# Lag attention's second part moved into the block and buffers of its first part, and two PSUM banks used in turn in the fixed-point attention

## The edit

In the fixed-point attention, outputs and turned values (and the projection) swap banks 6 and 7 from unit to unit, and the waits follow: the outputs of a unit no longer wait until those of the unit before are moved; the turned values wait for that in their place. In the lag attention `windows_out` has no block and no buffers of its own now: it becomes the tail of the `windows` block, its buffers lie in the ring `U` of the first part (free once the last logits are summed, `k.bonded`), and the last group's `to_positions`, `centre`, `exponential`, `normaliser` and store are put among its first units. The three small tables are made within `windows`, behind the normalisation. The rest of `windows_out` is as before, with other semaphores.

```diff
--- before.py
+++ after.py
@@ -373,7 +373,18 @@
         ZN = sb("a0_proj_negative", [128, 2, GT])
         ZB = sb("a0_proj_bias", [128, 2, KC])
         lin = [k.PS[:, 0:2], k.PS[:, 2:4]]
-        ST, PV, misc = k.PS[:, 4:6], k.ps[6], k.ps[7]
+        ST = k.PS[:, 4:6]
+
+
+        def outputs_bank(u):
+            return k.ps[6 + u % 2]
+
+        def values_bank(u):
+            return k.ps[7 - u % 2]
+
+        def projections_bank(v):
+            return k.ps[7 - v % 2]
+
         minus_magic, minus_half, minus_half8 = k.EPS[:, 2:3], k.EPS[:, 3:4], k.EPS[:, 4:5]
 
         def pairs_of(v):
@@ -460,6 +471,8 @@
 
             def turn_values(v, projections):
                 p, s = v // GS, v % GS
+                if v >= 3:
+                    pe.wait_ge(k.out_moved, v - 2)
                 if s == 0:
                     pe.wait_ge(k.v_rounded, 2 * (p + 1))
                 if v >= 1:
@@ -467,29 +480,32 @@
                 if projections:
                     pe.wait_ge(k.biased, projections)
                 for j in range(4):
-                    mm = nc.tensor.transpose(misc[0:S, j * 128:(j + 1) * 128], VT[:, p % 2, j, s * S:(s + 1) * S], k.IDENT[:, :])
+                    mm = nc.tensor.transpose(values_bank(v)[0:S, j * 128:(j + 1) * 128], VT[:, p % 2, j, s * S:(s + 1) * S], k.IDENT[:, :])
                 mm.then_inc(k.turned, 1)
 
-            def weigh(v):
+            def weigh(v, projections):
                 s = v % GS
                 pe.wait_ge(k.copied, v + 1)
-                pe.wait_ge(k.values, v + 1)
-                if v >= 1:
-                    pe.wait_ge(k.out_moved, v)
+                pe.wait_ge(k.values, min(v + 2, UNITS))
+                if v >= 2:
+                    pe.wait_ge(k.out_moved, v - 1)
+                if projections:
+                    pe.wait_ge(k.biased, projections)
                 for j in range(4):
                     for r in range(2):
                         a, b = j * 128 + r * 64, r * GT + j * S
-                        mm = nc.tensor.matmul(PV[r * 64:r * 64 + 64, j * S:(j + 1) * S], V[:, s, a:a + 64],
+                        mm = nc.tensor.matmul(outputs_bank(v)[r * 64:r * 64 + 64, j * S:(j + 1) * S], V[:, s, a:a + 64],
                                               PT[:, v % 2, b:b + S], start=True, stop=True)
                 mm.then_inc(k.weighted, 1)
 
-            def project(g, m, turned):
+            def project(g, m, turned, v):
                 pe.wait_ge(k.out_done, 8 * (g + 1))
+                pe.wait_ge(k.out_moved, min(v - 4, UNITS))
                 pe.wait_ge(k.values, turned)
                 if g + m:
                     pe.wait_ge(k.biased, KC * g + m)
                 for j in range(8):
-                    mm = nc.tensor.matmul(misc[:, 0:GT], k.WPROJ[:, j, m * 128:(m + 1) * 128], OT[:, g % 2, j, :],
+                    mm = nc.tensor.matmul(projections_bank(v)[:, 0:GT], k.WPROJ[:, j, m * 128:(m + 1) * 128], OT[:, g % 2, j, :],
                                           start=(j == 0), stop=(j == 7))
                 mm.then_inc(k.projected, 1)
 
@@ -504,7 +520,7 @@
                 for n, r in todo[:2]:
                     half(n, r)
                 if unit(v - 4):
-                    weigh(v - 4)
+                    weigh(v - 4, projections)
                 if unit(v - 2):
                     turn_values(v - 2, projections)
                     turned += 1
@@ -513,7 +529,7 @@
                 for n, r in todo[2:]:
                     half(n, r)
                 if projection_of(v):
-                    project(*projection_of(v), turned)
+                    project(*projection_of(v), turned, v)
                     projections += 1
 
         @block.scalar
...
@@ -1785,6 +1801,186 @@
+def windows_out(nc, k, skewed, room, free):
+    PAD = S + LAGS - 1
+    RING = 4
+    SLOTS = range(-2, UNITS + 8)
...
+    V32, at = part(0, (RING, HEADS, 32))
+    WD, at = part(at, (RING, KC, S * 8))
+    WH, at = part(at, (2, KC, 8, S))
+    PT, at = part(at, (2, 2 * GT))
+    OT, at = part(at, (2, KC, GT), 128)
+    Tr, PV, val, proj = [k.PS[:, 0:2], k.PS[:, 2:4]], k.ps[4:6], k.ps[6], k.ps[7]
...
+    def gpsimd(pool):
+        pool.wait_ge(k.bonded, free)
+        nc.gpsimd.memset(V32[:, :, :, :], 0.0).then_inc(k.padded, 1)
+
+    def sync(sp, store):
+        sp.wait_ge(k.loaded, 16 * (B - GS))
+        sp.wait_ge(k.bonded, free)
+        for b in range(B):
+            if b == RING + 2:
+                store(NG - 1)
+            if b == B - GS:
+                sp.wait_ge(k.loaded, 16 * B)
+            if b >= RING:
+                sp.wait_ge(k.multiplied, b - RING + 1)
+            sp.dma_start(WD[:, b % RING], skewed[b].rearrange("(m x) -> m x", m=KC)[:, 0:S * PAD * 8]
+                         .rearrange("m (t c) -> t m c", c=PAD * 8)[:, :, (LAGS - 1) * 8:]).then_inc(k.arrived[b % RING], 16)
+
+    def tensor(pe, to_positions):
...
+        for v in SLOTS:
+            if v == -2:
+                pe.wait_ge(k.signed, 2 * NG)
+            if v % 2 == 0 and unit(v + 2):
+                values(v // 2 + 1)
+            if unit(v):
+                turn(v)
+            if v in (-2, 0):
+                to_positions(NG - 1, v + 2)
+                to_positions(NG - 1, v + 3)
+            if v == 2:
+                pe.wait_ge(k.shifted, B)
+            if unit(v - 2):
+                weigh(v - 2)
+            if projection_of(v):
+                project(*projection_of(v))
+
+    def scalar(act, exponential):
+        act.wait_ge(k.bonded, free)
+        for v in SLOTS:
+            if v == 2:
+                exponential(NG - 1)
+            if unit(v):
+                act.wait_ge(k.turned, v + 1)
+                if v >= 2:
+                    act.wait_ge(k.weighted, v - 1)
+                nc.scalar.activation(PT[:, v % 2].rearrange("p (r c) -> p r c", r=2), Tr[v % 2][0:S, :, 0:GT],
+                                     ACT.Copy).then_inc(k.copied, 1)
...
+    def vector(dve, centre, normaliser):
...
+        def normalise(b):
+            wd = WD[:, b % RING].rearrange("p m (c h) -> p m h c", h=8)
+            total = k.RSUM[:, b, :].rearrange("p (m h) -> p m h", m=KC)
+            dve.wait_ge(k.inverted, b // GS + 1)
+            dve.wait_ge(k.arrived[b % RING], 16 * (b // RING + 1))
+            if b >= 2:
+                dve.wait_ge(k.turned, 2 * (b - 2) + 2)
+            for m in range(KC):
+                done = nc.vector.tensor_tensor(WH[:, b % 2, m], wd[:, m], total[:, m].unsqueeze(2).to_broadcast([S, 8, S]), ALU.mult)
+            done.then_inc(k.multiplied, 1)
+
+        dve.wait_ge(k.bonded, free)
+        dve.wait_ge(k.padded, 1)
+        for v in SLOTS:
+            b = v // 2 + 1
+            if v % 2 == 0 and b < B:
+                dve.wait_ge(k.summed, b + 1)
+                if b >= RING:
+                    dve.wait_ge(k.weighted, 2 * (b - RING) + 2)
+                v32 = V32[:, b % RING].rearrange("p (a e) w -> p a e w", e=2)
+                for e in range(2):
+                    done = nc.vector.tensor_tensor(v32[:, :, e, DH3 * e:DH3 * e + DH3], pairs(val[0:S, 0:D])[:, :, e, :],
+                                                   pairs(k.A2VB[:, :])[:, :, e, :], ALU.add)
+                done.then_inc(k.values, 1)
+                normalise(b)
+                if b < 2:
+                    centre(NG - 1, 2 * b)
+                    centre(NG - 1, 2 * b + 1)
+                if b == 3:
+                    normaliser(NG - 1)
...
+    out.tensor, out.scalar, out.gpsimd, out.vector, out.sync = tensor, scalar, gpsimd, vector, sync
+    return out
@@ -1833,11 +2029,14 @@
         def pool_adds_before(n):
             return sum(i < n for i in ON_POOL)
 
+        later = windows_out(nc, k, skewed, U[:, :, :, :, :].rearrange("p a b c d -> p (a b c d)"), QUADS * NG)
         block = st.enter_context(nc.Block())
 
         @block.tensor
         def _(pe):
             norm.tensor(pe)
+            pe.wait_ge(k.a2_w, 16 * k.a2_loads)
+            nc.tensor.matmul(k.ps[0][:, 0:LAGS], k.WPOS[:, :], k.REL[:, :], start=True, stop=True).then_inc(k.routed, 1)
             def disp(x):
 
                 norm.before(pe, max((x + 1) * GT, 3 * FT + 1))
@@ -1934,6 +2133,8 @@
             strain(0, 1)
             damage(0)
             pe.wait_ge(k.offset, 3)
+            pe.wait_ge(k.indexed, 1)
+            pe.wait_ge(k.lifted, 2)
             for g in range(NG):
                 x = g + 1
                 more = x < NG
@@ -1969,13 +2170,16 @@
                 opened(1)
                 for j in range(4, QUADS):
                     quad(g, j)
-            for s in range(GS):
-                to_positions(NG - 1, s)
+            later.tensor(pe, to_positions)
 
         @block.scalar
         def _(act):
             norm.scalar(act)
             norm.done(act)
+            act.wait_ge(k.a2_w, 16 * k.a2_loads)
+            nc.scalar.mul(k.A2W["nstrain"], k.A2W["strain"], -1.0).then_inc(k.lifted, 1)
```

(181 more changed lines are left out.)

## The program it belongs to

```python
def _L0_attn_ref(x, w_qkv, w_proj, b_proj):          # 16 heads of 64
    q, k, v = (make_fxp(tohd(q)), make_fxp(tohd(k)), make_fxp(tohd(v)))
    dots = make_fxp(jnp.einsum('bhnd,bhmd->bhnm', q, k) * scale)
    attn = make_fxp(jax.nn.softmax(dots, axis=-1))
    out = make_fxp(jnp.einsum('bhnm,bhmd->bhnd', attn, v))
    ...
    out = make_fxp(jnp.einsum('bne,de->bnd', out, w_proj) + b_proj)

def _L2_attn_ref(x, ...):                            # 16 heads of 16, delta = 32
    disp = (x @ w_disp + b_disp).reshape(Bx, Tx, NH, BD).transpose(0, 2, 1, 3)
    val = (x @ w_val + b_val).reshape(Bx, Tx, NH, HS).transpose(0, 2, 1, 3)
    ...
    bond_act = gelu(strain @ w_strain + b_strain + state[:, :, :, None, :] @ w_state_i + state_win @ w_state_j + rel_emb @ w_pos)
    bond_logits = (bond_act @ w_bond_out)[..., 0] + b_bond_out[0]
    damage_act = gelu(strain @ w_damage + b_damage)
    damage = jax.nn.sigmoid((damage_act @ w_damage_out)[..., 0] + b_damage_out[0])
    logits = bond_logits - damage * 10.0
    weights = jax.nn.softmax(logits, axis=-1)
    out = jnp.einsum('bntd,bntde->bnte', weights, val_win)
    return out.transpose(0, 2, 1, 3).reshape(Bx, Tx, Cx) @ w_cproj + b_cproj
```

## The kernel as it stood

| | |
|---|---|
| time, median of 3 runs | 2467.01 us (2463.93 to 2473.69) |
| profiled execution, its time | 2469.91 us |
| its span | 2468.1 us |
| TensorE matmul busy | 2147.1 us (87%) |
| VectorE busy | 1639.0 us (66%) |
| ScalarE busy | 1246.6 us (51%) |
| GpSimd busy | 682.4 us (28%) |

### Profiler output for the unedited kernel

The page is one execution under the profiler, slowest core; times in us unless marked ns, Lnnn a source line. Parts: engine busy times, 40 slices in busy tenths (PEclk is TensorE's granted clock), DMA queues, the critical chain, the costliest instruction groups (busy, mean ns, idle before and its releaser), DMA issues. The chain is left out here.

```text
span 2468.1 us, 47739 instructions
## 1 busy us (share of the span) xinstructions
PE 2147.1 (87%) x18803; PEld 1608.4 (65%) x18803; DVE 1639.0 (66%) x3113; ACT 1246.6 (51%) x2358; POOL 682.4 (28%) x532
## 2 busy tenths in 40 slices
PE   8999999789799999968999677777599997899866
PEld 6777787644488888748898355555476543677545
DVE  1778778489766666652222489999777865799732
ACT  2777777454355554522222378888433412455433
POOL 0787867300000000003332111010100000688434
PEclk9999999799899999879999699898688998899778
DMA  6000000082000000046887200000121000000067
GB/s 225 4 2 2 2 1 2 1 236 64 1 2 1 1 2 1 1 160 245 302 309 265 72 1 12 17 10 18 47 71 45 2 3 1 1 2 2 1 210 252
DMA packets 58632, 160.13 MB, mean 65 GB/s; under 512 B 9274, under 2 KB 37180, under 8 KB 52780
## 3 DMA queue, kind: packets, MB, share of 16 engines
q1 hardware_dynamic: 52268, 140.30, 17.4%
q0 software_dynamic: 6144, 16.79, 1.9%
HBM read 124.98 MB, written 32.08 MB: 64 GB/s over the span
## 5 line engine op out<-in xcount | busy, mean ns | idle before, releaser
L186 POOL TENSOR_TENSOR normed_x<-ln_centred,ln_rstd 128x832 f32<-128x832 f32 x27 | 52.9, 1962 | 1017.4 <-ACT ln_rstd L179 1017.2
L2023 ACT ACTIVATE w_inner<-w_inner 128x1040 f32<-128x1040 f32 (+31 forms) x256 | 207.2, 868 | 8.0 <-DVE w_inner L2105 4.2
L339 PE MATMUL banks<-normed_x,weights_a 128*128 128x260 f32 x768 | 209.4, 399 | 0.0
L430 PE MATMUL banks<-normed_x,weights_a 128*128 128x260 f32 x768 | 197.3, 395 | 0.0
L1912 PE MATMUL banks<-w_inner,attn_logit_weights 128*32 128x260 f32 (+25 forms) x2048 | 130.5, 387 | 62.6 <-ACT w_inner L2023 62.5
L2100 DVE SCALAR_TENSOR_TENSOR w_inner<-w_as,pos_term,w_bs 128x520 f32<-128x520 f32 (+31 forms) x256 | 158.8, 628 | 30.0 <-ACT w_bs L1993 17.5
L1702 DVE TENSOR_TENSOR tile_buffers<-tile_act,banks 128x128 f32<-128x128 f32 x160 | 46.1, 288 | 184.1 <-ACT tile_act L1546 184.1
L1912 PEld LDWEIGHTS banks<-w_inner,attn_logit_weights 128*32 128x32 f32 x2048 | 94.5, 125 | 90.9 <-ACT w_inner L2023 78.8
L430 PEld LDWEIGHTS banks<-normed_x,weights_a 128*128 128x128 f32 x768 | 136.6, 190 | 19.6 <-DVE a_moved L638 0.2
L339 PEld LDWEIGHTS banks<-normed_x,weights_a 128*128 128x128 f32 x768 | 133.7, 192 | 16.7 <-issue 0.2
L1472 PE MATMUL banks<-tile_buffers,weights_b 128*128 128x128 f32 x992 | 133.7, 283 | 9.9 <-DMA weights_b<-in_experts 7.6
(11 more groups left out here) (369 smaller groups left out, 5392.6 us busy)
## 6 DMA issues: line engine op xcount, KB each, us to landing
weights_b<-in_experts SPq DMA_DIRECT2D x27, 1536.0 KB, 8.1
weights_more<-in_experts SPq DMA_DIRECT2D x13, 1536.0 KB, 8.1
skewed_weights<-weights_b SPq DMA_DIRECT2D x8, 1576.2 KB
weights_b<-in_experts SPq DMA_DIRECT2D x16, 641.0 KB, 5.8
wo_weights<-skewed_weights SPq DMA_DIRECT2D x32, 264.1 KB
patches<-in_patches SPq DMA_DIRECT2D x8, 768.0 KB, 9.3
weights_a<-in_attn_wqkv SPq DMA_DIRECT2D x2, 3072.0 KB, 11.5
moe_shared<-expert_rows SPq DMA_DIRECT2D x12, 512.0 KB, 6.3
```

What stands on the lines that cost most here:

```text
L186: nc.gpsimd.tensor_tensor(dst[:, :, cols[t]], XC[:, t], RB[:, t % 2].unsqueeze(1).to_broadcast([128, KC, FT]), ALU.mult).then_inc(n.normed, 1)
L339: mm = nc.tensor.matmul(bank[:, 0:GT], k.WQKV[:, c, at:at + 128], k.XN[:, c, g * GT:(g + 1) * GT], start=(c == 0), stop=(c == KC - 1))
L430: mm = nc.tensor.matmul(lin[n % 2][:, r, 0:GT], k.WQKV[:, c, at:at + 128], k.XN[:, c, g * GT:(g + 1) * GT], start=(c == 0), stop=(c == KC ...
L2023: nc.scalar.activation(inner, inner, ACT.Gelu).then_inc(k.gelu0, 1)
```

## Timing with the edit

The edit saved 0.73% of the run time.

The changed kernel took 2449.41 us (median of 5 runs, 2441.36 to 2453.37) against 2467.01 us before (5 runs, 2462.79 to 2473.69): ratio 0.9927, 95% interval 0.9897 to 0.9956, some 18 us less. Medians and ratios leave out the executions in which the chip was in its slower state.

The account below looks back on a forecast made before the run. TensorE was taken to bound the fixed-point attention, a chain of small steps through all engines the lag attention's seam. Attention 3.5 + tables 2.5 + seam 12.5 + clock 2 = 20.5 us, 2467.0 to 2446.5 us, range 2435 to 2458.

Parts of the forecast that it names:

- The seam: Lag attention, behind the last logits: loads start at once and turned weights come earlier; 12.5 us, plus 2 us of clock.
- the shorter chain: Lag attention behind the last logits: last group's chain and a barrier no longer delay turned weights; 12 to 13 of 15 us.
- the clock: TensorE behind the last logits: half clock probably comes as before; 2 us counted as mean share of a possible 10.3 us.
- The start of the chain: Lag attention: loads start with the last logits' end at 1760.3, first turned weights at about 1766.5 instead of 1781.3.
- The holes of several microseconds: TensorE behind the last logits: gaps of several microseconds still remain, so the half clock probably comes as before.
- The fixed-point attention: Outputs stop waiting for VectorE's move of the unit before, but turned values wait some 0.6 us later; 3 to 4 us saved.
- The sum of waits: Fixed-point attention: outputs' waits for VectorE's move of the unit before, worth 7.8 us in all.
- The small tables: Gap of 4.15 us ahead of the normalisation: one barrier stays, tables fall where ScalarE and VectorE wait anyway; 2.5 us saved.
- The rival that would have made it no faster: Last-group steps stall the pipeline, half clock costs 10 us, attention waits cost TensorE; about 2470 us; within 0.5% 0.11, slower 0.03.

Follow-up runs that it names:

- the attention's part alone: Kernel before with only the fixed-point attention's change (two banks in turn, waits moved), lag attention as before: 2458.03 us against 2465.1, ratio 0.9981.
- the lag attention's part: Changed kernel with the fixed-point attention function of before, so only the lag attention is changed: 2454.03 us against 2465.1, ratio 0.9966.

## Looking back

### Why the forecast was right in its sum and wrong in its parts

The forecast was 2446.5 us, 20.5 us less than before, in a range of 2435 to 2458; measured were 2449.4 us, about 18 less, and about 16 less in twelve more runs. **The main cause is the seam of the lag attention**: from the last logits to the closing barrier it took 143.1 to 143.6 us in three traces of the old form and 129.0 to 129.1 in three of the new one.

*The seam: the forecast was 12 to 13 us by the shorter chain and 2 by the clock; 14.3 us came, by another split.* The start of the chain was read rightly: the first weights are turned 6.0 us behind the last logits instead of 20.9. But with the last group's steps ahead of the images in the same block, without the barrier and with early loads, the seam took 139.9 us, only 3 to 4 less than before. The other 10.9 us come from the mixing: the last group's steps no longer stand ahead of the first image, whose weights are turned 10.9 us earlier, and from there to the seventh image it takes the same 30 us in all forms (30.2, 30.2 and 30.5). It stays the same because two effects cancel. Against it, VectorE does 9 us of centring and normalising among the images. For it, the clock: in the old form it fell 3.0 us behind the logits and stayed at 0.50 for 47.8 us (images 5.0 us apart, against 2.8 at full clock); in the new one it was half for 6.8 us and for 13.6 us and full for 10.3 us between. TensorE was busy for 8.0 us of that full spell, work that at half clock would have taken some 14 (an estimate from 5.0 and 2.8). So the clock gave about 6 us, where the forecast counted 2, and the chain some 8, where it counted 12 to 13: two terms of the seam were mis-sized, and that they cancel is luck. The holes of several microseconds that were expected in TensorE's new seam are 2.4 us at most, against 8.7 in the old one. The Trainium skill, TensorE: Matmul & The Clock Gate, section "HAM oscillation — how this bites in real kernels", tells that bursts of matmuls with waits between them come to run at the lower clock; the trace agrees in that everything behind the idle 8.7 us ran at 0.50, but the clock had fallen 3.2 us before that idle time began. Keeping TensorE busy in the new seam with nine matmuls that nothing reads took off only one more microsecond of it (128.0), so its holes are not all of the reason. (That kernel's median, 2441.9 us, was 7 us below the changed one's; 2.6 us of it lie in the stage behind the seam, which had the half clock for 10.7 us and not 20.)

*The fixed-point attention: forecast 3 to 4 us; the stretch fell by 9.5 (means of four and three traces), and some 5 of it came back behind it.* This is the step that failed. The sum of waits was read up to 440 us only (7.8 us), but the attention ran to 496, and in its last units, which have no feature work to fill a wait, stood half of them (8.1 us in 5 waits): 15.8 us in 21 waits over the whole stretch. And the wait was taken to come back ahead of the turned values; there it is 2.8 us in 2 waits of the matmuls, and 4.7 us in 9 of the weight loads. 8 units took 48.8 us instead of 49.4, and from the twelfth projection to the last it took 73 instead of 78. With the banks in turn and the old wait kept, 8 units took 49.7, the stretch 447.1, and nothing was gained, so it is the wait and not the banks alone. The Trainium skill, Perfetto Trace Analysis, section "Matmuls", advises independent groups of matmuls to rotate through PSUM banks so that the evacuation of one overlaps the next; these traces agree only once the wait has moved too.

What the forecast didn't have is what is given back: the FFN behind the attention took 156.6 to 156.8 us in four traces with the new attention, 153.3 to 153.4 in three with the old one, as it starts at a granted clock of 0.51 in its first 10 us and not 0.83. The whole difference arises there: the 151st matmul of the FFN starts 25.7 to 26.0 us behind the barrier instead of 22.5. In three of the four the softmax attention took some 417.4 us (414.2 in the fourth), where the old ones have 414.3 to 415.0. (The kernel with the old wait in the new banks has an FFN of 156.9 too, and gained nothing.) So about 5 of the 9.5 us are lost again, and the attention's part alone was timed at a ratio of 0.9981 (0.9961 to 1.0001), 4.7 us. What is left is close to the forecast's 3 to 4 us, but by luck: the gain was mis-sized, and its loss behind it wasn't foreseen.

*The small tables: forecast 2.5 us; the gap ahead of the normalisation fell from 4.15 to 1.60 us,* 2.55 less.

*The rival that would have made it no faster* wanted the last group's steps to stall the images, the half clock to last longer and the attention's waits to cost TensorE. The half clock lasted 20 us instead of 48, the seventh image's weights were turned 14.6 us earlier, and the waits shrank.

What stays open: by the traces the lag attention's part brings 14 to 18 us (502.5 to 506.3 against a mean of 520.8), by its times alone 8 (ratio 0.9966, 0.9950 to 0.9982) to 11 by the medians. The two traces with 502.5 us are of the fastest executions of their kernels, 8 and 5 us below the medians; the one with 506.3 us is at the median of its kernel. One cause is seen: the stretch ahead of the seam, whose code didn't change but for its start, took 373.4, 373.5, 377.3, 376.7 and 378.6 us in five traces of the new block, and 373.9 to 375.3 in three of the old one, with other patterns of the granted clock. Their mean is 1 us more, the largest 4; the rest of the difference isn't located.

### What to carry to other kernels

Read the waits of a resource up to the end of its stretch: where the filling work runs out, the same wait costs more (here 1.6 us each time instead of 0.5). When two parts are joined, ask what TensorE does while the other engines finish the first: here work in that gap went with 20 us at the lower clock instead of 48. And look at the stretch behind a faster one: it can start at another clock than before (0.51 instead of 0.83 here), so a gain can be given back there.

### What the runs showed of the hardware that was not expected

The granted clock is part of a stretch's state: the FFN's code was the same in all kernels and took some 153.3 or 156.7 us, by the clock at its start (0.83 or 0.51 over 10 us). In the same way the stage behind the lag attention took 165.3 us with the nine matmuls added and 167.5 to 167.9 in the seven other traces. The first 10 us of it with the new attention:

```profile
485.20:495.20 10.00, 8.59 (x48) 4.21 (x48) 7.12 (x10) 5.13 (x8) 0.22 (x1) 0.51 0.87 340
495.20:505.20 10.00, 8.46 (x88) 5.05 (x87) 6.24 (x7) 3.65 (x7) 5.67 (x3) 0.83 1.02 329
```

and of the kernel before:

```profile
496.40:506.40 10.00, 7.97 (x73) 4.00 (x74) 8.23 (x12) 5.82 (x10) 0.85 (x1) 0.83 0.88 340
506.40:516.40 10.00, 8.40 (x72) 4.97 (x73) 5.13 (x7) 3.98 (x8) 4.99 (x3) 1.00 1.01 314
```

In 20 us TensorE did 136 matmuls in the one and 145 in the other. And in the seam the clock fell to half behind 10 us in which TensorE was busy for 7.8 us (the changed kernel, with a wait of 1.5 us just before) and for 9.1 us (with the nine matmuls added, no wait over 1 us among them):

```profile
1758.20:1768.20 10.00, 7.75 (x150) 5.66 (x148) 9.71 (x19) 5.97 (x13) 0.00 (x0) 1.00 0.48 127
...
1766.30:1776.30 10.00, 9.08 (x148) 6.80 (x151) 9.83 (x18) 3.93 (x12) 0.00 (x0) 1.00 0.50 121
```
